# Two mixture-of-experts FFNs: experts padded to blocks of 128 rows instead of tiles of 256

## What was changed

Experts are padded to blocks of 128 rows. A tile still has 256 rows, now two blocks, each found by its own table entry, loaded by its own DMA and multiplied with its own expert's weights. The static number of tiles of a group becomes (blocks + 7) / 2, rounded up: 36+36 and 44+28. The tables have an entry for each block, the zeroed tail of an expert is 128 rows long, and row r of a tile now lies on partition r % 128, in loads and in the first FFN's stores. The first group's gathers come two slots earlier after its last tile.

```diff
+BLOCK = [128, 128]
+NBMAX = 88
...
-        self.n_tiles = 2 * self.cap // ST + E - 1
+        full, parts = 2 * self.cap // self.block, ST // self.block
+        self.n_tiles = -(-(full + E - 1) // parts)
+        self.n_blocks = self.n_tiles * parts
...
-        comb(EXP_START + first.n_tiles + EXP_LAG + 1 + 9 * n, b)
+        comb(EXP_START + first.n_tiles + EXP_LAG - 1 + 9 * n, b)
...
-                        w = at_weights[n] = pe.value_load(tab[g.k][0:1, NTMAX + j:NTMAX + j + 1],
-                                                          min_val=0, max_val=(E - 1) * EW)
+                        parts = ST // g.block
+                        at_weights[n] = []
+                        for k in range(parts):
+                            at = g.n_blocks + parts * j + k
+                            at_weights[n].append(pe.value_load(tab[g.k][0:1, at:at + 1], min_val=0, max_val=(E - 1) * EW))
                         for k in range(2):
+                            w = at_weights[n][k % parts]
                             o = u.t[:, k * HALF:k * HALF + UP]
...
-                first = sp.value_load(tab[g.k][0:1, j:j + 1], min_val=0, max_val=g.rows - ST)
-                sp.dma_start(xld[n % 4][:, 0:2 * g.width], slot_rows(xs[g.k], first)).then_inc(loaded[n % 4], 16)
+                parts = ST // g.block
+                for k in range(parts):
+                    first = sp.value_load(tab[g.k][0:1, parts * j + k:parts * j + k + 1], min_val=0, max_val=g.rows - g.block)
+                    width = ST // parts // P * g.width
+                    sp.dma_start(xld[n % 4][:, k * width:(k + 1) * width], block_rows(xs[g.k], first, g.block)).then_inc(loaded[n % 4], 16)
...
-                    sp.dma_start(ys[g.k][j * ST:(j + 1) * ST, :].rearrange("(p k) d -> p (k d)", p=P), yo[n % 4][:].rearrange("p k d -> p (k d)"))\
+                    sp.dma_start(ys[g.k][j * ST:(j + 1) * ST, :].rearrange("(k p) d -> p k d", p=P), yo[n % 4][:])\
                         .then_inc(stored[n % 4], 16)
```

More of the change, by code:

```diff
@@ L41 @@
 GROUPS = [[[0, 1, 2, 3], [4, 5, 6, 7]], [[0, 1, 2, 3, 4], [5, 6, 7]]]
-NTMAX = 48
+BLOCK = [128, 128]
+NBMAX = 88
 K_ID, K_MARGIN, K_ONES, K_E, K_J = 0, P, P + E * E, P + E * E + E, P + E * E + 2 * E
-K_STEP = K_J + NTMAX
+K_STEP = K_J + NBMAX
 K_TOKEN = K_STEP + KT * E
@@ L58, in __init__ @@
         self.cap = len(batches) * N
-        self.stride = self.cap + ST
+        self.block = BLOCK[f]
+        self.stride = self.cap + self.block
         self.width = XW if f else D
-        self.n_tiles = 2 * self.cap // ST + E - 1
+        full, parts = 2 * self.cap // self.block, ST // self.block
+        self.n_tiles = -(-(full + E - 1) // parts)
+        self.n_blocks = self.n_tiles * parts
+        self.n_spare = self.n_blocks - full
         self.spare = E * self.stride
-        self.rows = self.spare + (E - 1) * ST
+        self.rows = self.spare + self.n_spare * self.block
         self.first_tile = first_tile
@@ L80 @@
 GMAX = max(len(g.batches) for g in GS)
-TRASH, N_EMPTY = 2 * GMAX * N, (2 * E - 1) * ST
+TRASH, N_EMPTY = 2 * GMAX * N, max((E + g.n_spare) * g.block for g in GS if g.f)
+assert max(g.n_blocks for g in GS) <= NBMAX
 TILES = [[(g, j) for g in GS if g.f == f for j in range(g.n_tiles)] for f in range(2)]
@@ L306, in build @@
         tri, ones = sb("tri", [P, P], F32R), sb("ones", [P, P], F32R)
-        zero = sb("zero", [P, ST])
+        zero = sb("zero", [P, D])
         ident, margin = const[:, K_ID:K_ID + P], const[:, K_MARGIN:K_MARGIN + E * E]
@@ L334, in build @@
         shift = sb("shift", [P, 2 * max(len(g.batches) for g in GS if g.f == 0) * KT])
-        ev, lv = sb("ev", [1, NTMAX]), sb("lv", [1, NTMAX])
-        tab = [sb(f"tab{g.k}", [1, 2 * NTMAX + E], I32) for g in GS]
+        tab = [sb(f"tab{g.k}", [1, 2 * g.n_blocks + E], I32) for g in GS]
         sa, sbf = sb("sa", [P, N]), sb("sbf", [P, N])
@@ L339, in build @@
         here = top[0]
-        ge, gt_ = sb("ge", [1, NTMAX * E]), sb("gt_", [1, NTMAX * E])
-        ms = sb("ms", [P, 2, GMAX * KT * E])
+        ge, gt_, ev, lv = [], [], [], []
+        for f in range(2):
+            top[0] = here
+            n = max(g.n_blocks for g in GS if g.f == f)
+            ge.append(sb(f"ge{f}", [1, n * E]))
+            gt_.append(sb(f"gt_{f}", [1, n * E]))
+            ev.append(sb(f"ev{f}", [1, n]))
+            lv.append(sb(f"lv{f}", [1, n]))
+            if f == 0:
+                ms = sb("ms", [P, 2, max(len(g.batches) for g in GS if g.f == 0) * KT * E])
+            assert top[0] <= here + 64 * D
         top[0] = here
         yg = sb("yg", [P, 4, 2, 2, D])
-        assert 2 * NTMAX * E + 2 * GMAX * KT * E <= 16 * D
         xld = [sb(f"xld{k}", [P, 2 * XW]) for k in range(4)]
@@ L462, in downs, with block_rows @@
             return r2[:, at:at + n * D].rearrange("p (e w) -> p e w", w=D)
-        def slot_rows(t, at):
-            return t[bass.ds(at, ST), :].rearrange("(p k) d -> p (k d)", p=P)
+        def block_rows(t, at, n):
+            return t[bass.ds(at, n), :].rearrange("(p k) d -> p (k d)", p=P)
         def x_batch(t, b):
@@ L471, in by_tile, with loaded_by @@
             return t[:].rearrange("p (e t) -> p t e", e=E)
+        def loaded_by(f, at):
+            n, k = 0, (BASE[f] + at) % 4
+            for g, j in TILES[0] + TILES[1][:at + 1] if f else TILES[0][:at + 1]:
+                if (g.f * BASE[1] + g.first_tile + j) % 4 == k:
+                    n += 16 * (ST // g.block)
+            return n
         def xn_tile(i, t, width):
@@ L595, in exp @@
                         n = BASE[f] + s
-                        pe.wait_ge(loaded[n % 4], 16 * (n // 4 + 1))
+                        pe.wait_ge(loaded[n % 4], loaded_by(f, s))
                     if up:
@@ L632, in exp @@
                     n = BASE[f] + s - 7
-                    w = at_weights.pop(n)
+                    at = at_weights.pop(n)
                     if s == 7:
@@ L639, in exp @@
                     for k in range(2):
+                        w = at[k % len(at)]
                         mm(tile(u.t, k), tile(ht[n % 2], k), wd[:, bass.ds(w + W_A, D)], start=True, stop=False)
@@ L1145, in table @@
                 t = tab[g.k]
-                n = NTMAX
+                n = g.n_blocks
+                at_or_after, of_those, expert, place = ge[g.f][:, 0:n * E], gt_[g.f][:, 0:n * E], ev[g.f][:, 0:n], lv[g.f][:, 0:n]
                 dve.wait_ge(u.full, u.filled)
@@ L1149, in table @@
                 dve.wait_ge(u.free, u.freed)
-                v.tensor_scalar(ti[:], cnt[:], float(ST - 1), None, ALU.add).then_inc(*tabs.up())
+                v.tensor_scalar(ti[:], cnt[:], float(g.block - 1), None, ALU.add).then_inc(*tabs.up())
                 dve.wait_ge(tabs.sem, tabs.n)
-                v.tensor_scalar(ti[:], ti[:], 8, None, ALU.logical_shift_right).then_inc(*tabs.up())
+                v.tensor_scalar(ti[:], ti[:], g.block.bit_length() - 1, None, ALU.logical_shift_right).then_inc(*tabs.up())
                 dve.wait_ge(tabs.sem, tabs.n)
@@ L1158, in table @@
                 dve.wait_ge(tabs.sem, tabs.n)
-                tile_no = const[0:1, K_J:K_J + n]
+                block_no = const[0:1, K_J:K_J + n]
                 def by_expert(a):
                     return a.unsqueeze(1).to_broadcast([1, n, E])
-                v.tensor_tensor(ge[:].rearrange("p (j e) -> p j e", e=E), tile_no.unsqueeze(2).to_broadcast([1, n, E]),
+                v.tensor_tensor(at_or_after.rearrange("p (j e) -> p j e", e=E), block_no.unsqueeze(2).to_broadcast([1, n, E]),
@@ L1165, in table @@
                                 by_expert(cum[0:1]), ALU.is_ge).then_inc(*tabs.up())
                 dve.wait_ge(tabs.sem, tabs.n)
-                v.tensor_reduce(ev[:], ge[:].rearrange("p (j e) -> p j e", e=E), AX.X, ALU.add)
-                v.tensor_tensor(gt_[:].rearrange("p (j e) -> p j e", e=E), ge[:].rearrange("p (j e) -> p j e", e=E),
+                v.tensor_reduce(expert, at_or_after.rearrange("p (j e) -> p j e", e=E), AX.X, ALU.add)
+                v.tensor_tensor(of_those.rearrange("p (j e) -> p j e", e=E), at_or_after.rearrange("p (j e) -> p j e", e=E),
@@ L1169, in table @@
                                 by_expert(tf[0:1]), ALU.mult).then_inc(*tabs.up())
                 dve.wait_ge(tabs.sem, tabs.n)
-                v.tensor_reduce(lv[:], gt_[:].rearrange("p (j e) -> p j e", e=E), AX.X, ALU.add).then_inc(*tabs.up())
+                v.tensor_reduce(place, of_those.rearrange("p (j e) -> p j e", e=E), AX.X, ALU.add).then_inc(*tabs.up())
                 dve.wait_ge(tabs.sem, tabs.n)
-                v.tensor_tensor(lv[:], tile_no, lv[:], ALU.subtract).then_inc(*tabs.up())
+                v.tensor_tensor(place, block_no, place, ALU.subtract).then_inc(*tabs.up())
@@ L1174, in table @@
                 dve.wait_ge(tabs.sem, tabs.n)
-                v.tensor_scalar(lv[:], lv[:], float(ST), None, ALU.mult).then_inc(*tabs.up())
```

(24 more changed lines are left out.)

## The program it belongs to

```python
x = x + 0.5 * ffn(layernorm(x))
x = x + attn(layernorm(x))
x = x + 0.5 * ffn(layernorm(x))

def ffn(x):                                   # D = 128, H = 176, E = 8, K = 2
    scores = softmax(xf @ gate_w.T); _, idx = top_k(scores + gate_b, 2)
    rw = scores at idx, zero elsewhere        # (T, E)
    h  = silu((xf @ w1[e] + b1[e]) * (xf @ w3[e] + b3[e]))   # every expert e
    y  = sum over e of rw[:, e] * (h @ w2[e] + b2[e])
    return y + expert(xf, sw1, sb1, sw3, sb3, sw2, sb2)
```

## The kernel as it stood

| | |
|---|---|
| median of 3 runs | 1133.99 us (1132.8 to 1135.37) |
| the profiled execution's own time | 1135.6 us |
| its span in the trace | 1133.8 us |
| PE busy | 969.5 us (86%) |
| DVE busy | 798.7 us (70%) |
| ACT busy | 642.5 us (57%) |
| POOL busy | 547.0 us (48%) |
| tiles in all | 156 (78 for each FFN) |
| loads of `xld` | 156, of 128 or 130 KB |

### Profiler output for the unedited kernel

The page is one execution under the profiler, slowest core; times in us unless marked ns, Lnnn a source line. Parts: engine busy times, 40 slices in busy tenths (PEclk is TensorE's granted clock), DMA queues, the critical chain, the costliest instruction groups (busy, mean ns, idle before and its releaser), DMA issues.

```text
span 1133.8 us, 20999 instructions
## 1 busy us (share of the span) xinstructions
PE 969.5 (86%) x6008; PEld 864.9 (76%) x6008; DVE 798.7 (70%) x2461; ACT 642.5 (57%) x1219; POOL 547.0 (48%) x552
## 2 busy tenths in 40 slices
PE   2676579989999899999999999999998988799940
PEld 2556468989998777777878787878787888699940
DVE  5777868774578577798878787876666765455853
ACT  3222135555776678675758586867454555477720
POOL 1077754442177527770605050505042677777772
PEclk9787789999999999999999999999999999899985
DMA  9311222334355211110101010101212233433765
GB/s 373 115 47 49 80 87 82 99 111 146 118 165 158 89 35 45 47 47 1 37 3 37 3 34 5 34 6 34 62 36 62 78 91 93 123 110 108 237 196 186
DMA packets 65150, 98.24 MB, mean 87 GB/s; under 512 B 14000, under 2 KB 48432, under 8 KB 64368
## 3 DMA queue, kind: packets, MB, share of 16 engines
q1 hardware_dynamic: 47760, 61.34, 17.4%
q0 software_dynamic: 17280, 35.56, 9.7%
HBM read 51.36 MB, written 49.48 MB: 89 GB/s over the span
## 4 chain that ended last, share of the span: by engine, by line
PE 66%; DVE 15%; issue 7%; ACT 4%; POOL 3%; DMA 2%; SPq 2%; POOLq 0%; DVEq 0%; ACTq 0%
PE rp L509 5%; PE rp L511 5%; PE rp L510 5%; PE accs L509 4%; PE accs L511 4%; PE accs L510 4%; PE rp L623 4%; PE rp L625 3%; PE rp L624 3%; PE rp L567 3%; POOL ys L1388 3%; PE rp L568 3%; PE rp L613 3%; PE m L719 3%; PE accs L641 2%
## 5 line engine op out<-in xcount | busy, mean ns | idle before, releaser
L1364 POOL DMA_INDIRECT xs<-xn,idx x256 | 259.8, 1015 | 390.2 <-DVE idx L1111 289.3
L1409 POOL DMA_INDIRECT yg<-ys,row x128 | 132.9, 1038 | 112.2 <-DMA ys<-yo 67.5
L1388 POOL DMA_INDIRECT ys<-v_lf,ids x156 | 150.9, 967 | 64.9 <-issue 44.8
L1215 DVE TENSOR_TENSOR es_l<-rp,es_h 128x256 fp32r<-128x256 f32 x156 | 65.8, 422 | 122.3 <-ACT u L817 118.5
L898 ACT ACTIVATE ua<-rp 128x1024 f32<-128x1024 f32 x64 | 65.5, 1024 | 122.0 <-PE rp L511 120.8
L623 PE MATMUL rp<-wb,es_h 128*128 x312 | 115.7, 371 | 8.3 <-issue 6.9
L509 PE MATMUL accs<-a_h,v_h 128*128 128x512 f32 x256 | 106.1, 414 | 11.5 <-DVE a_l L952 7.7
L808 ACT ACTIVATE es_h<-rp 128x256 fp32r<-128x256 f32 x156 | 59.6, 383 | 97.8 <-PE rp L625 95.7
L511 PE MATMUL accs<-a_l,v_h 128*128 128x512 f32 x256 | 102.8, 402 | 0.0
L510 PE MATMUL accs<-a_h,v_l 128*128 128x512 f32 x256 | 102.4, 400 | 0.0
L625 PE MATMUL rp<-wb,es_h 128*128 x312 | 101.9, 327 | 0.0
(11 more groups left out here) (211 smaller groups left out, 2798.1 us busy)
## 6 DMA issues: line engine op xcount, KB each, us to landing
xld<-xs SPq DMA_DIRECT2D x78, 130.0 KB
xld<-xs SPq DMA_DIRECT2D x78, 128.0 KB
ys<-yo SPq DMA_DIRECT2D x78, 128.0 KB
yz<-ys SPq DMA_DIRECT2D x32, 256.0 KB, 4.3
X<-x SPq DMA_DIRECT2D x8, 512.0 KB, 16.7
xs<-xn,idx POOLq DMA_INDIRECT x256
out<-X SPq DMA_DIRECT2D x16, 256.0 KB
ys<-v_lf,ids POOLq DMA_INDIRECT x156, 2.4
```

The lines of the kernel that those rows point to most:

```text
L1364: gp.indirect_dma_start(out=xs[g.k], out_offset=at, in_=xn_tile(i, t, g.width), in_offset=None)\
L1388: gp.indirect_dma_start(out=ys[TILES[f][m][0].k], out_offset=at, in_=tile(leaving(m), k), in_offset=None)\
L1409: gp.indirect_dma_start(out=yg[:, at % 4, q, j, :], out_offset=None, in_=ys[g.k], in_offset=place)\
```

## On the chip

Run time went up by 1.0%.

The changed kernel takes 1149.01 us (median, 1143.14 to 1150.64), the kernel before 1134.68 us beside it: a ratio of 1.0102, with a 95% interval of 1.0076 to 1.0129. It is slower by about 1%, though 12 of 156 tiles are gone. The profiled execution took 1148.46 us, its span is 1146.7 us.

What follows compares the result with a forecast made beforehand. The prediction took TensorE to bound the first FFN and POOL's indirect DMAs the second: 1134.0 - 14.4 - 15.2 + 3 = 1107.4 us. It predicted 1107.5 us, between 1099 and 1119.

Steps and rivals of the forecast that it cites:

- A tile costs TensorE 2.40 us in the first FFN: First FFN: TensorE is busy throughout, so six tiles fewer save 6 x 2.40 = 14.4 us.
- POOL limits the second with two DMAs of 1.27 us a tile: Second FFN: POOL's indirect DMAs set the pace, 2.54 us a tile against TensorE's 2.40.
- the price of the six tiles in the second FFN: Second FFN: 12 indirect DMAs fewer on POOL save 12 x 1.27 = 15.2 us.
- POOL's ring: Second FFN: it already holds TensorE back, so TensorE's 14.4 us there are not added to the saving.
- All additions together cost 3 us: Whole change: register load, paired loads, longer tables, smaller pieces and earlier gathers are allowed 3 us together, an estimate.
- the 0.14 us between POOL and TensorE: Second FFN: the difference a tile between POOL's 2.54 and TensorE's 2.40 us hides TensorE's second register load.
- The gain of the first FFN is bounded by TensorE alone: First FFN: TensorE is the limit, busy all 20.00 us of a 20 us stretch; its six tiles give 14.4 us.
- The strongest way to a slower end: Both FFNs: tiles stretch to 2.75 us on TensorE, costing 25 and 15 us, about 1145 us; slower: chance 0.05.

## Looking back

### Why the prediction was wrong

The main cause of the slower time is the second weight address that TensorE fetches for each tile: a load into a register on its instruction queue, and the address arithmetic behind it. Where tiles follow one another with nothing between them, about half of the tiles, it raises a tile from 2.40 us to about 2.75 us. Where batches are prepared in between it costs less: put alone into the kernel before, it made the first 31 steps from tile to tile of the first FFN 0.23 us longer on average, and the first 38 of the second 0.22 us. Together this costs more than the 12 tiles saved. With one address a tile and all else as changed, the kernel takes 1124.5 us (0.9891 of the kernel before) and not 1149.0 (1.0102); the second address put into the kernel before, alone, takes that from 1136.9 to 1169.4 us.

The forecast was 1107.5 us: 14.4 us off for six tiles of TensorE's time in the first FFN, 15.2 us off for twelve indirect DMAs of POOL (GpSimd) in the second, and 3 us on for all that the change adds. Its steps:

- *A tile costs TensorE 2.40 us in the first FFN, and POOL limits the second with two DMAs of 1.27 us a tile.* Right, and so was the price of the six tiles in the second FFN. With one weight address, the second FFN came out 14.6 us shorter, for 15.2 forecast. One detail was not so: POOL's ring (at most eight tiles behind VectorE, DVE) did not hold TensorE back. Before the change the last 37 steps between tiles took 2.4 us each; POOL fell behind and finished later.
- *All additions together cost 3 us.* This is the step that failed. 3 us are 0.04 us for each of the 72 tiles of the first FFN, where by the prediction's own words nothing hides a register load, and the load got no price of its own. The trace of the kernel before had one on TensorE's queue for each of 156 tiles, 302 ns and 151 ns of register arithmetic. It fitted beside 2.40 us of matmuls with some 0.7 us to spare. A second address takes about 1.0 us of that queue, 0.65 for the load and the rest for three more address calculations, so some 0.35 us a tile came through. Alone in the kernel before, it made the first FFN's transposes 23.0 us longer; in the changed kernel they took 250.7 us for 238.8, though six tiles worth 14.4 us were gone.
- *In the second FFN the 0.14 us between POOL and TensorE hides the register load.* Wrong by the same size: 0.35 us is more than 0.14, TensorE became the limit, POOL waited at every tile between 1015 and 1104 us for what TensorE had let through late, and of 15.2 us only 2.3 were left.
- *The gain of the first FFN is bounded by TensorE alone.* Wrong as well, and hidden in the result. SyncE issues there a tile's two half-size loads and a store, and with a row address to fetch for each load it needs 2.65 us a tile. Two loads for each tile, put alone into the kernel before, took it from 1136.9 to 1152.9 us, most of it in the first FFN (14.8 us). With one weight address and one row address there, tiles came 2.41 us apart and the kernel took 1114.9 us. In the changed kernel itself this limit is almost covered by TensorE's: removing only the second row address gave 1143.9 us, 1.0068 of the kernel before against 1.0102, with intervals that overlap.
- *The strongest way to a slower end: the second register load and the two half-size loads stretch a tile to 2.75 us, about 1145 us.* That is what happened, nearly to the number, and a slower end had been given a chance of 5%. The Trainium skill, in "Perfetto Trace Analysis", section "Sequencer Loop", says that a sequencer pushes engine instructions into a queue but starts control instructions itself. The trace agrees: moving the load behind three matmuls moved the stall there and left the tile at 2.77 us.

What stays open: with one weight address a tile and, in the first FFN, one row address, the profiled execution is 19.6 us shorter than before, where 14.4 + 15.2 = 29.6 us of tiles were taken away. The second FFN gives 15.6 of it, the first FFN's tiles 9.4; their first transpose starts 4.2 us later, and the stretch between the FFNs is 1.2 us longer. Of the 5 us missing in the first FFN 2.6 lie between its 27th and 32nd tile, and 2.7 us lie there too when the two loads of a tile are put alone into the kernel before; why was not tried. That kernel still has the longer tables and the earlier gathers, neither of which was tried alone. Its runs differ by 6 us.

### What to carry to other kernels

Before work is cut into finer pieces with addresses found at run time, count what each engine's instruction queue does for one piece, register loads, address arithmetic and DMA issues, and hold the sum against the piece's time on the limiting engine. Here a tile had 2.40 us. TensorE's queue was busy for some 1.7 us of it, and a second address cost it 1.0; SyncE's was busy for 1.5 us, and a second load with its address cost it 1.1. By the register load alone, 0.65 us, TensorE's second address would just have fitted, by these numbers. An overhead that is hidden once is no evidence that a second one is; what counts is how much room is left. And when a limit is taken away and only half the gain comes, look at the engine that only issues: it has no busy share in the profile's first table.

### What the runs showed of the hardware

A register load from SBUF took 300 ns on TensorE's queue and 269 ns on SyncE's, with about 151 ns of arithmetic behind it. On TensorE's queue 0.65 us went by until the next load or address calculation could start, on SyncE's 0.71 us until the DMA. Three matmuls queued ahead of it did not cover it where the queue had no pause longer than 0.23 us in a tile; one load a tile was covered where the queue paused for 0.78 us.

The pieces' size did not hold the pace back. The Trainium skill, in "Perfetto Trace Analysis", section "What "DMA-bound" means", advises large descriptors where the issuing engine's track is solid with DMA work. Here only 1.09 us of SyncE's 2.65 us a tile were DMA issues (2 x 0.33 + 0.43). The halved pieces and the doubled issues stayed, and the pace came back from 2.70 to 2.41 us once the second register load of SyncE was gone, so the measurement puts the cost on the address.
